# Three of sixteen lattice products move from VectorE to GpSimd, with a ScalarE copy of the spread weights ahead of each

## The edit

Steps 3, 7 and 11 of each chunk leave VectorE. For each of them ScalarE copies the spread bank (128x512) into the first half of the score tile, which nothing else uses at that time, and GpSimd multiplies the copy by the tokens into the same ring tile as before. TensorE waits for these steps on a semaphore of their own. The other 13 products stay as they were. The calls are put between others in the lists of ScalarE and GpSimd.

```diff
@@ -83,6 +83,7 @@
 CHUNK_UNITS = (-(-CHUNK_POS // GROUP_POS) * UNITS, TOK_UNITS)
 
 SPREAD_RING = 4
+SHARED = (3, 7, 11)
 IDLE_AT = 256
 IDLE_IN = {41: 3, 42: 4, 43: 4}
 MLP_RING = 3
@@ -113,6 +114,11 @@
 
     rows = unit_positions(u) * V
     return [rows] if rows <= P else [SPLIT, rows - SPLIT]
+
+
+def shared_through(c, i):
+
+    return len(SHARED) * c + sum(m <= i for m in SHARED)
 
 
 def is_folded(u):
@@ -335,6 +341,7 @@
         y_ps, h0_ps, ah_ps, z_ps, mix_ps = bank[0], bank[1:3], bank[3:5], bank[5:7], bank[7]
         att_ps = [bank[7], bank[1]]
         gate_ps = [bank[7], bank[0]]
+        w_wide = p_sc[:, 0, 0:2 * CT].rearrange("p (n t) -> p n t", n=2)
         spread_ps = [[bank[2], bank[3], bank[4], bank[7]], [bank[3], bank[4], bank[5]]]
         lat_ps = [bank[5], bank[6]]
         proj_ps = [bank[7], bank[3]]
@@ -381,6 +388,7 @@
         xT_done, xT_ready, lg_done, lg_copied = sem("xT_done"), sem("xT_ready"), sem("lg_done"), sem("lg_copied")
         top_ready, lg_e_ready, w_ready = sem("top_ready"), sem("lg_e_ready"), sem("w_ready")
         wT_done, wT_ready, spread_done, z_ready = sem("wT_done"), sem("wT_ready"), sem("spread_done"), sem("z_ready")
+        wide_ready, z_shared = sem("wide_ready"), sem("z_shared")
         lat_done, latT_ready, proj_done, proj_read = sem("lat_done"), sem("latT_ready"), sem("proj_done"), sem("proj_read")
         base_ready = sem("base_ready")
 
@@ -619,6 +627,13 @@
                     root("att", 0)
                 if u == AT_NORM:
                     bases(0)
+            def weighted_wide(c, i):
+
+                n = shared_through(c, i)
+                pool.wait_ge(wide_ready, n)
+                tt(lat_z[i % SPREAD_RING], w_wide, lat_x[c][:].unsqueeze(1).to_broadcast([P, 2, CT]),
+                   ALU.mult).then_inc(z_shared, 1)
+
             def key_add(c):
 
                 pool.wait_ge(k_read, c + 1)
@@ -656,15 +671,21 @@
                 tt(gap_e[:], e_base[:], gap[:], ALU.pow).then_inc(gap_exp, 1)
 
             chunk_sums(1)
+            weighted_wide(0, 3)
+            weighted_wide(0, 7)
+            weighted_wide(0, 11)
             root("att", 1)
             root("lat1", 0)
             root("lat2", 0)
+            weighted_wide(1, 3)
             rope_add(0, 0)
             key_add(0)
             bases(1)
+            weighted_wide(1, 7)
             rope_add(0, 1)
             rope_add(0, 2)
             key_root(0)
+            weighted_wide(1, 11)
             rope_add(0, 3)
             rope_add(0, 4)
             rope_add(0, 5)
@@ -921,7 +942,10 @@
 
             def lattice(c, i):
 
-                pe.wait_ge(z_ready, c * DOUBLES + i + 1)
+                if i in SHARED:
+                    pe.wait_ge(z_shared, shared_through(c, i))
+                else:
+                    pe.wait_ge(z_ready, c * DOUBLES + i + 1 - shared_through(c, i))
                 for n in range(2):
                     ins = mm(lat_ps[c][n * D:(n + 1) * D, 0:CT], lat_w[:, 2 * i + n], lat_z[i % SPREAD_RING][:, n],
                              start=(i == 0), stop=(i == DOUBLES - 1), skip_group_check=True)
@@ -1385,6 +1409,13 @@
                 beside(u)
             rectify(TOK_UNITS - 1)
 
+            def copy_wide(c, i):
+
+                n, ring = shared_through(c, i), spread_ps[c]
+                act.wait_ge(spread_done, c * DOUBLES + i + 1)
+                wait_if(act, z_shared, n - 1)
+                go(w_wide, ring[i % len(ring)][:].rearrange("p (n t) -> p n t", n=2), ACT.Copy).then_inc(wide_ready, 1)
+
             def lattice_out(c):
                 act.wait_ge(lat_done, (c + 1) * DOUBLES)
                 go(latT[c], lat_ps[c][:, 0:CT], ACT.Copy).then_inc(latT_ready, 1)
@@ -1453,25 +1484,31 @@
                 wait_if(act, sec_done, m - 3)
                 go(hid[m % 4], mlp_ps[m % MLP_RING][:, 0:CT], ACT.Gelu, bias=e1_b[:, e:e + 1]).then_inc(h1_ready, 1)
 
+            copy_wide(0, 3)
             copy_hT(1)
             copy_qk(1)
             copy_v(1)
+            copy_wide(0, 7)
             att_exp(1)
             copy_eT(1)
+            copy_wide(0, 11)
             gate_rows(1)
             gate_copy(1)
             lattice_out(0)
             gate_exp(1)
             gate_weights_copy(1)
+            copy_wide(1, 3)
             rows_high(0)
             square(0, 0)
             copy_vT(0)
             square(0, 1)
+            copy_wide(1, 7)
             square(0, 2)
             key_square(0)
             square(0, 3)
             key_scale(0)
             square(0, 4)
+            copy_wide(1, 11)
             square(0, 5)
             square(0, 6)
             lattice_out(1)
@@ -1810,6 +1847,8 @@
                 beside(u)
             def weighted(c, i):
 
+                if i in SHARED:
+                    return
                 m, ring = c * DOUBLES + i, spread_ps[c]
                 dve.wait_ge(spread_done, m + 1)
                 tt(lat_z[i % SPREAD_RING], ring[i % len(ring)][:].rearrange("p (n t) -> p n t", n=2),
```

## The computation

```python
logits = jnp.einsum('bsd,ed->bse', x, gate_w)
top_logits, indices = jax.lax.top_k(logits, TOP_K)          # 6 of 64
scores = jax.nn.softmax(top_logits, axis=-1)
W_sel = lattice_weights[indices]
xW = jnp.einsum('bsd,bskde->bske', x, W_sel)
lattice_out = jnp.einsum('bske,bsk->bse', xW, scores)
proj = jnp.einsum('bsd,ed->bse', lattice_out, out_w) + out_b
h = x + proj                                                # then a layer norm
```

## Where the time went without the edit

| what | value |
|---|---|
| time, median of 3 runs (range) | 313.36 us (313.23 to 313.38) |
| the profiled execution: its own time, its span | 314.97 us, 313.2 us |
| TensorE matmul busy | 294.9 us (94%) |
| VectorE busy | 230.5 us (74%) |
| ScalarE busy | 179.2 us (57%) |
| GpSimd busy | 148.0 us (47%) |
| mean granted TensorE clock of that core | 0.975 |
| share of TensorE, VectorE, ScalarE, GpSimd in the chain that ended last | 67%, 17%, 5%, 3% |

### One profiled run, no edit

The page is one execution under the profiler, slowest core; times in us unless marked ns, Lnnn a source line. Parts: engine busy times, 40 slices in busy tenths (PEclk is TensorE's granted clock), DMA queues, the critical chain, the costliest instruction groups (busy, mean ns, idle before and its releaser), DMA issues.

```text
span 313.2 us, 6242 instructions; the slowest of 8 cores (309.2 to 313.2 us)
## 1 busy us (share of the span) xinstructions
PE 294.9 (94%) x2295; PEld 243.0 (78%) x2295; DVE 230.5 (74%) x550; ACT 179.2 (57%) x396; POOL 148.0 (47%) x215
## 2 busy tenths in 40 slices
PE   7599999999999999999999999999999999799893
PEld 5499999898989999889998988446558566568672
DVE  2736668898788888666586687698876888748785
ACT  1357676666677777775867675212132595475451
POOL 4005677676666766555456555011343247215311
PEclk9689999999999999999999999999999799989998
DMA  6990000000000000000000000000000000000000
GB/s 128 290 278 32 3 1 1 2 0 0 2 0 2 1 3 0 0 2 0 2 1 3 0 1 2 0 2 0 2 0 2 2 2 0 2 2 0 3 2 17
DMA packets 4139, 6.21 MB, mean 20 GB/s; under 512 B 1642, under 2 KB 2880, under 8 KB 3854
## 3 DMA queue, kind: packets, MB, share of 16 engines
q1 hardware_dynamic: 4110, 5.83, 6.8%
HBM read 5.69 MB, written 0.13 MB: 19 GB/s over the span
## 4 chain that ended last, share of the span: by engine, by line
PE 67%; DVE 17%; ACT 5%; issue 4%; POOL 3%; DMA 2%; SPq 1%; POOLq 0%; DVEq 0%; ACTq 0%
PE bank L741 12%; PE bank L743 12%; PE bank L728 6%; PE bank L926 5%; PE bank L757 5%; PE bank L755 5%; PE bank L754 5%; PE bank L918 2%; ACT p_sc L1432 2%; DMA pT<-in_w_blocks_dram 2%; PE bank L719 2%; PE bank L712 2%; DVE res L1969 2%; POOL p_sc L651 1%; DVE p_sum L1896 1%
## 5 line engine op out<-in xcount | busy, mean ns | idle before, releaser
L1575 DVE TENSOR_TENSOR ah_l<-bank,ah_h 128x450 fp32r<-128x450 f32 (+1 forms) x88 | 53.6, 610 | 41.7 <-ACT ah_h L1284 40.9
L523 POOL TENSOR_TENSOR prod<-prod,abar 128x450 f32<-128x450 f32 (+1 forms) x44 | 45.7, 1038 | 75.8 <-ACT prod L1292 75.7
L1284 ACT ACTIVATE ah_h<-bank 128x450 fp32r<-128x450 f32 (+1 forms) x88 | 47.0, 534 | 45.1 <-PE bank L743 43.3
L741 PE MATMUL bank<-mix,h_sb 128*128 128x150 f32 x336 | 72.0, 295 | 0.0
L743 PE MATMUL bank<-mix,h_sb 97*128 97x150 f32 x336 | 70.9, 292 | 0.0
L741 PEld LDWEIGHTS bank<-mix,h_sb 128*128 128x128 f32 x336 | 57.4, 191 | 4.8 <-issue 0.7
L743 PEld LDWEIGHTS bank<-mix,h_sb 97*128 97x128 f32 x336 | 53.9, 191 | 0.0
L1277 ACT ACTIVATE h_sb<-bank 128x512 f32<-128x512 f32 (+1 forms) x86 | 50.7, 595 | 3.8 <-PE bank L728 2.2
L531 POOL TENSOR_TENSOR prod<-prod 128x444 f32<-128x444 f32 x41 | 40.2, 980 | 5.9
L728 PE MATMUL bank<-w_hl,y_hl 128*128 128x512 f32 (+1 forms) x86 | 38.5, 452 | 3.5 <-DVE y_hl L1568 3.5
L754 PE MATMUL bank<-ah_h,w_h 128*128 128x450 f32 (+1 forms) x88 | 36.2, 412 | 0.0
(11 more groups left out here) (260 smaller groups left out, 502.1 us busy)
## 6 DMA issues: line engine op xcount, KB each, us to landing
lat_w<-in_lat_w_dram SPq DMA_DIRECT2D x1, 1024.0 KB, 7.3
vw<-in_q_w_dram SPq DMA_DIRECT2D x1, 1024.0 KB, 7.9
rows<-in_rows_dram SPq DMA_DIRECT2D x1, 516.0 KB, 6.2
pT<-in_w_blocks_dram SPq DMA_DIRECT2D x2, 256.0 KB, 6.1
vw<-in_e_w_dram SPq DMA_DIRECT2D x1, 512.0 KB, 8.3
x_t<-in_x_dram SPq DMA_DIRECT2D x1, 281.2 KB, 6.5
p_sc<-in_mask_dram SPq DMA_DIRECT2D x1, 256.0 KB, 8.1
e_w<-in_e_w_dram SPq DMA_DIRECT2D x1, 256.0 KB, 8.4
```

Of the source, the lines that this page charges most:

```text
L523: ins = tt(nodes, nodes, abar[:].unsqueeze(1).to_broadcast([CH, width // V, V]), ALU.mult)
L741: mm(ah_ps[pair][:, at:at + 2 * V], h0_sb[:, u % 2, 0, chans], mix[:, 0], start=(q == 0), stop=False, skip_group_check=True)
L1284: go(ah_h[:, pair, 0:width], ah_ps[pair][:, 0:width], ACT.Copy).then_inc(ah_high, 1)
L1575: tt(ah_l[:, pair, 0:width], ah_ps[pair][:, 0:width], ah_h[:, pair, 0:width].bitcast(F32), ALU.subtract).then_inc(ah_ready, 1)
```

## A guess before measuring

TensorE was taken to bound both lattices; almost nothing was expected back from VectorE, and one stall was added: 313.36 + 1.0 = 314.4 us. The prediction was 314.3 us, range 313.1 to 315.1.

## Measured

Slower: a run takes 0.7% more time than it did.

The changed kernel takes 315.43 us (median of four runs, 315.05 to 315.78) where the kernel before took 313.37 us (four runs, 313.23 to 313.56): 1.007 times as long, with a 95% interval of 1.0049 to 1.0091, so 2.06 us more. The forecast was 314.3 us with a range up to 315.1. Executions in which the cores of one die ran over 1% longer at a lower clock, or that took over 1.5% more than the fastest, are left out of every median here.

A forecast was written before the change was run, and what follows sets the result against it.

The forecast's parts named there:

- step 11 of the first [chunk] ... I count no stall: First lattice, TensorE: enough other work between spread and lattice product of the moved step, so no stall.
- 313.36 + 1.0: Whole kernel: time before plus the 1.0 us late lattice product in the second chunk, giving 314.4 us.
- the relieved VectorE brings nothing: Lattices: six products of 0.68 us leave VectorE, already ahead of TensorE, so almost nothing comes back.
- The stall at step 11 of the second chunk: Second lattice, TensorE: copy queued behind key scale and square, product ends at 234.85, lattice product starts 1.0 us late.
- the push by step 7: Second chunk, GpSimd: step 7's product moves rotary addition and key root back, and the key scale by about 0.4 us.
- 1.15 had been put: GpSimd product of 512 columns: put at 1.15 us, from 1.04 us for 450 columns.
- 1.35 had been put: Step 11, second chunk, ScalarE: copy starts near 233.05, after its spread ran at 231.70.
- the delay is kept to the end: After the second lattice: TensorE has no gap before the scores, so the 1.0 us delay stays in the total.

## Afterwards

### Why the prediction was wrong

**The main cause of the measured outcome, as far as it is the kernel's.** TensorE bounds the two lattices (the 16 steps of expert products of each chunk of tokens), and two of the six moved products hold it up. The larger part is step 11 of the second chunk. TensorE waits 1.07 us for its GpSimd product, and the second lattice grows from 19.24 to 20.37 us on every core. With that one product given back to VectorE it is 19.24 us again. The smaller part is 0.30 us in the first lattice. It is gone (17.10 back to 16.80 us) when step 11 of the first chunk is given back too. With both back the kernel took 313.14 us beside 313.44 us for the kernel before, a ratio of 1.0000 (0.9978 to 1.0023). With 0.23 us that came back behind the lattices the change adds 1.20 us of work to every core, of the 2.06 us measured. The other 0.86 us did not repeat.

**The step that failed: "step 11 of the first [chunk] ... I count no stall".** The prediction put this term at nothing, because TensorE has enough other work between the spread and the lattice product of that step. The first lattice came out 0.30 us longer by it. The prediction asked only whether that product would be ready in time for its own lattice matmul, which it was. It did not ask what runs on VectorE meanwhile. The addition of the attention bias went from 0.29 to 0.59 us, and that addition stands in the chain of attention, layer norm and transpose that TensorE waits for. With this product given back the addition took 0.29 us again, on all eight cores. The Trainium skill, page "SBUF — State Buffer", section "Who interferes with whom", says that a VectorE instruction with two SBUF inputs contends with a GpSimd instruction that reads SBUF, and that the order of issue decides which of the two blocks. The trace agrees as to which instruction is slowed: the addition with two SBUF inputs, issued second, took 0.59 us and ended 0.14 us after the GpSimd product, while the one with a PSUM input ahead of it, under the same product, took its 0.29 us. That 0.14 us is less than the addition takes alone, so not all of it waited.

**The second step that failed is the sum "313.36 + 1.0".** It takes the median of three executions as the place from which a change of 1 us can be read. With the missed 0.30 us put in, the sum would still have lain inside the stated range, up to 315.1; the 0.86 us that did not repeat carried the time out of it. When both kernels were timed again, ten runs beside 17, the ratio was 0.998 (0.9944 to 1.0017). The slowest core decides the time, and in seven of the eight profiled executions it is the one that reached the lattices last. In the profiled execution after the change that core had waited in its first 22 us

```profile
PE bank L749 <- DVE y_hl L1605: 4.8, 1, 4.8
```

and in that of the kernel before

```profile
PE bank L728 <- DVE y_hl L1568: 3.5, 1, 3.5
```

Both had a granted clock of 0.72 in the stretch from 10 to 22 us, and the one after the change reached the lattices 1.30 us later, as much as it had waited longer. Over the cores of these two executions this wait runs from 1.4 to 4.8 us. The change touches no line of that part of the program. The slowest core after the change reached the lattices 5.3 us behind the first core, that of the kernel before 3.9 us. So the 0.8 us between the spans of these two slowest cores is about 1.3 us of start and 1.2 us of work, less 1.7 us that the core of the kernel before lost to its clock. That the 0.86 us in the medians is such chance of the starts fits all runs, but it was not isolated, and its cause stays open.

**The clock was no term of the sum, and with the change less time is lost to it.** The fastest core of each execution shows the added work almost bare: median 307.7 us in 58 executions before, 308.75 us in 14 after. The average core does not show it. When both were timed on one chip, the mean span of a core was 310.22 us before and 310.31 us after, with a mean granted clock of 0.984 before and 0.989 after. TensorE's wait of 1.07 us is not enough for that: with one product moved so that TensorE waited 1.06 us there, five of eight profiled cores still lost over 2 us to the clock. What else in the change does it is open. So the change is shown to add 1.20 us of work; that it makes the kernel slower by so much is not.

**That the relieved VectorE brings nothing was right for the lattices.** The prediction read that TensorE had waited only 1.0 us for VectorE's products, where none was moved. That wait is 1.0 us still. With four products moved (steps 3 and 7 of each chunk) both lattices take what they took before.

**The stall at step 11 of the second chunk was right in place and mechanism, and nearly in size.** The prediction gave 1.0 us: ScalarE reaches the copy only after the key scale and a square, and the product of step 7 pushes the key root and with it the key scale back by 0.4 us. The delay was 1.14 us. The copy called ahead of the key scale cut the wait from 1.07 to 0.22 us. With that step moved alone the second lattice took 19.87 us, so the push by step 7 is 0.5 us. The GpSimd product took 1.27 us where 1.15 had been put. Its source, 1.04 us for 450 columns, was a mean over two shapes: the products of 450 columns alone took 1.07 us. These two terms fell 0.2 us short, the delay only 0.14: the copy began 1.30 us after the start of its spread, where 1.35 had been put.

**That the delay is kept to the end held, but for 0.2 us.** From the first spread to the issue of the last output a core takes 117.25 us instead of 116.05: 1.20 us, where the lattices add 1.43. Of the other 0.23 us, 0.16 lie ahead of the first exponential, where VectorE's idle time between two instructions of the query norm went from 0.21 to 0.03 us. All six other profiled executions had that as well, also with a single product moved. In the one with four moved products it was lost again further on (116.05 us). Why the gap closes, and where the remaining 0.07 us lie, is not shown.

### What to carry to other kernels

Before an operation leaves an engine for a longer route, take the engine that bounds the stage and ask for each moved piece how long it can wait there. The question is then when the first engine of the new route reaches the piece in its own list: here 0.85 of 1.13 us was a copy queued behind work that waited for something else, a key scale that waited 2.14 us for GpSimd. Ask also which chains of the old engine run beside the new operation, and whether their instructions read two tiles of SBUF. Here, moving work off an engine that was ahead gained nothing in the lattices, while one late piece was paid in full in its stage. Where eight cores start unevenly, compare stage lengths, the fastest cores and the mean granted clock; here the slowest core's median of four runs was off by almost 1 us, and a kernel with more work took no longer on the average core.

### What the runs showed of the hardware

- A 128x512 fp32 product on GpSimd, both inputs in SBUF, took 1.27 us, against 0.68 us for VectorE's with one input in PSUM, and a ScalarE copy of the bank 0.59 us: 1.86 us of engine time in place of 0.68.
- VectorE's 128x128 fp32 addition with both inputs in SBUF took 0.59 us beside a GpSimd product and 0.29 us without. Additions with an input in PSUM kept 0.29 us.
- Behind the second lattice the granted clock fell (0.88 in the mean of 236 to 250 us) on a core whose TensorE had been busy without a gap in the stretch shown. The same 0.88 cost six cores of another execution nothing; 0.76 in that stretch cost 1.35 us, and a fall to 0.88 in the mean of 270 to 284 us cost 1.65 us.
- A wait of 1.06 us a few us ahead of it did not prevent these losses on five of eight cores. With the whole change the mean granted clock over all cores was 0.989, beside 0.984 for the kernel before on the same chip.
- The eight cores reached the first lattice 3.9 us apart in one execution and 5.3 us in another. TensorE's first long wait for VectorE took from 1.4 to 4.8 us on them.
